# Per-tile destination ranges in place of whole chunks in the edge-count stage of a graph attention and expert kernel

## What was changed

Each edge tile has its own range of at most 38 destinations (`span`), and its pair one-hot covers this range alone, up to 380 columns. The columns run by destination first and source tile second (key = 10 x dst + source tile), so that a tile's range is one contiguous stretch, and a chunk boundary cuts it in two. The matmul of a tile and a chunk covers the part of the range that lies in the chunk. The matmul that begins a chunk writes PSUM with a stride of 10 elements, and `keep` reads PSUM so. There are 16 buffers of 500 columns in place of 8 of 1,000, and two VectorE operations fewer make the keys.

```diff
-    RO, RG, PG = 8, 2, 2
+    RO, RG, PG = 16, 2, 2
...
-    EC = NE // NC
+    EN = NE // N
     MARGIN = 250
     KC = NT * DC
-    SP = 512
...
-    met = [[c for c in range(NC) if -EC - MARGIN < c * EC - t * T < T + MARGIN] for t in range(ET)]
+    span = [[d for d in range(N) if -EN - MARGIN < d * EN - t * T < T + MARGIN] for t in range(ET)]
+    span = [(d[0], d[-1] + 1) for d in span]
+    met = [range(a // DC, (b - 1) // DC + 1) for a, b in span]
...
-    OR = at(o_h + 20480, [T, RO, 2, KC], F16)
+    OR = at(o_h + 20480, [T, RO, KC], F16)
...
             def keep(c):
                 act.wait_ge(s_cm, reach[c][1])
-                A(CT[:, :, c * DC:c * DC + DC], PS[0:T, c % 3, 0:KC].rearrange("p (i n) -> p i n", n=DC), ACT.Copy
+                A(CT[:, :, c * DC:c * DC + DC], PS[0:T, c % 3, 0:KC].rearrange("p (n i) -> p i n", n=DC), ACT.Copy
                   ).then_inc(s_ce, 1)
...
-            link(V.tensor_scalar(EQ[:, 0, :], EF[:, 0, :], 1.0 / T, 0.5 / T - 0.5, ALU.mult, ALU.add))
-            link(V.tensor_scalar(EQ[:, 1, :], EF[:, 1, :], 1.0 / DC, 0.5 / DC - 0.5, ALU.mult, ALU.add))
-            link(V.tensor_copy(EG[:, :, :], EQ[:, :, :]))
-            link(V.scalar_tensor_tensor(EK[:, 1, :], EG[:, 0, :], -float(T), EF[:, 0, :], ALU.mult, ALU.add))
-            link(V.scalar_tensor_tensor(EK[:, 0, :], EG[:, 1, :], float(SP - DC), EF[:, 1, :], ALU.mult, ALU.add))
-            V.scalar_tensor_tensor(EK[:, 0, :], EG[:, 0, :], float(DC), EK[:, 0, :], ALU.mult, ALU.add
+            link(V.tensor_scalar(EQ[:, :], EF[:, 0, :], 1.0 / T, 0.5 / T - 0.5, ALU.mult, ALU.add))
+            link(V.tensor_copy(EG[:, :], EQ[:, :]))
+            link(V.scalar_tensor_tensor(EK[:, 1, :], EG[:, :], -float(T), EF[:, 0, :], ALU.mult, ALU.add))
+            V.scalar_tensor_tensor(EK[:, 0, :], EF[:, 1, :], float(NT), EG[:, :], ALU.mult, ALU.add
                                    ).then_inc(s_keys, 1)
...
-                    c, w = met[t][0], len(met[t])
-                    V.tensor_scalar(OR[:, t % RO, 0:w, :], iok[:, 0:w, :], float(SP * c), KEY[:, t:t + 1], ALU.add,
+                    a, w = NT * span[t][0], NT * (span[t][1] - span[t][0])
+                    V.tensor_scalar(OR[:, t % RO, 0:w], iok[:, 0:w], float(a), KEY[:, t:t + 1], ALU.add,
                                     ALU.is_equal).then_inc(s_or, 1)
...
-                    for w, c in enumerate(met[t]):
+                    for c in met[t]:
                         place = PS[0:T, c % 3, 0:KC]
+                        lo, hi = max(span[t][0], c * DC), min(span[t][1], (c + 1) * DC)
+                        first = span[t][0]
                         if t == reach[c][0]:
...
-                            M(place.rearrange("p (i n) -> p i n", n=DC), idh[0:T, 0:T], CT[:, :, c * DC:c * DC + DC],
+                            M(place.rearrange("p (n i) -> p i n", n=DC), idh[0:T, 0:T], CT[:, :, c * DC:c * DC + DC],
                               start=True, stop=False)
-                        ins = M(place, OL[:, t, :], OR[:, t % RO, w, :], start=False, stop=t == reach[c][1] - 1)
+                        ins = M(place[:, NT * (lo - c * DC):NT * (hi - c * DC)], OL[:, t, :],
+                                OR[:, t % RO, NT * (lo - first):NT * (hi - first)],
+                                start=False, stop=t == reach[c][1] - 1)
                     ins.then_inc(s_cm, 1)
```

More of the change, by code:

```diff
@@ L69, in build @@
     NC = N // DC
-    EC = NE // NC
+    EN = NE // N
     MARGIN = 250
     KC = NT * DC
-    SP = 512
-    assert ET % 2 == 0 and KC <= SP and EC * NC == NE
-    met = [[c for c in range(NC) if -EC - MARGIN < c * EC - t * T < T + MARGIN] for t in range(ET)]
+    assert ET % 2 == 0 and KC <= 512 and EN * N == NE
+    span = [[d for d in range(N) if -EN - MARGIN < d * EN - t * T < T + MARGIN] for t in range(ET)]
+    span = [(d[0], d[-1] + 1) for d in span]
+    met = [range(a // DC, (b - 1) // DC + 1) for a, b in span]
     reach = [(min(t for t in range(ET) if c in met[t]), max(t for t in range(ET) if c in met[t]) + 1)
              for c in range(NC)]
-    assert all(1 <= len(m) <= 2 for m in met)
+    assert all(1 <= len(m) <= 2 and b - a <= DC for m, (a, b) in zip(met, span))
     assert all(reach[c][0] >= reach[c - 3][1] for c in range(3, NC))
@@ L107, in build @@
     EF = at(o_h + 20480 + 2048, [85, 2, 2 * T], F32)
-    EQ = at(o_h + 20480 + 4096, [85, 2, 2 * T], I32)
-    EG = at(o_h + 20480 + 6144, [85, 2, 2 * T], F32)
+    EQ = at(o_h + 20480 + 4096, [85, 2 * T], I32)
+    EG = at(o_h + 20480 + 6144, [85, 2 * T], F32)
     EK = at(o_h + 20480 + 8192, [85, 2, 2 * T], F32)
-    OR = at(o_h + 20480, [T, RO, 2, KC], F16)
+    OR = at(o_h + 20480, [T, RO, KC], F16)
     o = o_e
@@ L195, in build @@
     o_k = o_h + 20480 + 16000
-    iok = at(o_k, [T, 2, KC], F16)
+    iok = at(o_k, [T, KC], F16)
     iot = at(o_k + 2048, [T, T], F16)
@@ L774, in _ @@
                                              base=0, pattern=[[-1, 128]], channel_multiplier=1))
-            link(nc.gpsimd.iota(iok[:, :, :], [[SP, 2], [1, KC]], base=0, channel_multiplier=0,
+            link(nc.gpsimd.iota(iok[:, :], [[1, KC]], base=0, channel_multiplier=0,
                                 allow_small_or_imprecise_dtypes=True))
@@ L1191, in _ @@
             link(V.tensor_copy(EF[:, :, :], ED[:, :, :, :].rearrange("q s a p -> q s (a p)")))
-            link(V.tensor_scalar(EQ[:, 0, :], EF[:, 0, :], 1.0 / T, 0.5 / T - 0.5, ALU.mult, ALU.add))
-            link(V.tensor_scalar(EQ[:, 1, :], EF[:, 1, :], 1.0 / DC, 0.5 / DC - 0.5, ALU.mult, ALU.add))
-            link(V.tensor_copy(EG[:, :, :], EQ[:, :, :]))
-            link(V.scalar_tensor_tensor(EK[:, 1, :], EG[:, 0, :], -float(T), EF[:, 0, :], ALU.mult, ALU.add))
-            link(V.scalar_tensor_tensor(EK[:, 0, :], EG[:, 1, :], float(SP - DC), EF[:, 1, :], ALU.mult, ALU.add))
-            V.scalar_tensor_tensor(EK[:, 0, :], EG[:, 0, :], float(DC), EK[:, 0, :], ALU.mult, ALU.add
+            link(V.tensor_scalar(EQ[:, :], EF[:, 0, :], 1.0 / T, 0.5 / T - 0.5, ALU.mult, ALU.add))
+            link(V.tensor_copy(EG[:, :], EQ[:, :]))
+            link(V.scalar_tensor_tensor(EK[:, 1, :], EG[:, :], -float(T), EF[:, 0, :], ALU.mult, ALU.add))
+            V.scalar_tensor_tensor(EK[:, 0, :], EF[:, 1, :], float(NT), EG[:, :], ALU.mult, ALU.add
                                    ).then_inc(s_keys, 1)
             dve.wait_ge(s_const, 13)
-            link(V.scalar_tensor_tensor(EF[:, 0, :], EG[:, 1, :], float(EC), LIN[:, :, :].rearrange("q a p -> q (a p)"),
+            link(V.scalar_tensor_tensor(EF[:, 0, :], EF[:, 1, :], float(EN), LIN[:, :, :].rearrange("q a p -> q (a p)"),
                                         ALU.mult, ALU.subtract))
-            V.tensor_scalar(EF[:, 1, :], EF[:, 0, :], float(-EC - MARGIN), None, ALU.is_gt, ALU.add,
+            V.tensor_scalar(EF[:, 1, :], EF[:, 0, :], float(-EN - MARGIN), None, ALU.is_gt, ALU.add,
                             accum_out=FS[:, 0:1]).then_inc(s_cs, 1)
@@ L1294, in _ @@
                                             ALU.add, ALU.is_equal).then_inc(s_go, 1)
-                            V.tensor_scalar(OR[:, u, 0, :], iok[:, 0, :], 0.0, KEY[:, bass.ds(2 * t + u, 1)],
+                            V.tensor_scalar(OR[:, u, :], iok[:, :], 0.0, KEY[:, bass.ds(2 * t + u, 1)],
                                             ALU.add, ALU.is_equal).then_inc(s_go, 1)
@@ L1298, in _ @@
                     V.tensor_copy(CT[:, :, bass.ds(c * DC, DC)],
-                                  PS[0:T, 5, 0:KC].rearrange("p (i n) -> p i n", n=DC)).then_inc(s_gk, 1)
-                    V.tensor_scalar(KEY[:, :], KEY[:, :], -float(SP), None, ALU.add).then_inc(s_gk, 1)
+                                  PS[0:T, 5, 0:KC].rearrange("p (n i) -> p i n", n=DC)).then_inc(s_gk, 1)
+                    V.tensor_scalar(KEY[:, :], KEY[:, :], -float(KC), None, ALU.add).then_inc(s_gk, 1)
                     dve.wait_ge(s_gk, 2 * c + 2)
@@ L1816, in _ @@
                     pe.wait_ge(s_gk, 2 * c)
-                    M(PS[0:T, 5, 0:KC], ZT[:, :], iok[:, 0, :], start=True, stop=False)
+                    M(PS[0:T, 5, 0:KC], ZT[:, :], iok[:, :], start=True, stop=False)
                     with pe.Fori(0, ET // 2) as t:
@@ L1820, in _ @@
                             pe.wait_ge(s_go, c * (2 * ET) + 4 * t + 2 * u + 2)
-                            M(PS[0:T, 5, 0:KC], OG[:, u, :], OR[:, u, 0, :], start=False,
+                            M(PS[0:T, 5, 0:KC], OG[:, u, :], OR[:, u, :], start=False,
                               stop=False).then_inc(s_gu, 1)
-                    M(PS[0:T, 5, 0:KC], ZT[:, :], iok[:, 0, :], start=False, stop=True).then_inc(s_gd, 1)
+                    M(PS[0:T, 5, 0:KC], ZT[:, :], iok[:, :], start=False, stop=True).then_inc(s_gd, 1)
                 pe.wait_ge(s_gk, 2 * NC)
```

## The computation

```python
N = x.shape[0]
loops = jnp.arange(N, dtype=edge_index.dtype)
src = jnp.concatenate([edge_index[0], loops])
dst = jnp.concatenate([edge_index[1], loops])
h = jax.nn.elu(_gat_layer(x, src, dst, W1, att_src1, att_dst1, b1, concat=True))
out = _gat_layer(h, src, dst, W2, att_src2, att_dst2, b2, concat=False)
...
# in _gat_layer, for every edge:
e = jax.nn.leaky_relu(al_s[src] + al_d[dst], NEG_SLOPE)
m = jax.ops.segment_max(e, dst, num_segments=N)
ex = jnp.exp(e - m[dst])
denom = jax.ops.segment_sum(ex, dst, num_segments=N)
out = jax.ops.segment_sum(h[src] * (ex / denom[dst])[:, :, None], dst, num_segments=N)
```

## Baseline

| what | value |
|---|---|
| time, median of 3 runs | 1366.8 us (1366.4 to 1366.89) |
| profiled execution: own time / span | 1367.77 us / 1366.0 us |
| mean granted TensorE clock | 0.959 |
| busy: TensorE / VectorE / ScalarE / GpSimd | 91% / 66% / 45% / 12% |
| shares of the chain that ended last | PE 51%, DVE 27%, ACT 8%, issue 7%, DMA 4% |

### Its profile

How to read it: one execution, slowest core, us unless ns; L and a number is a source line. 1 busy time by engine, 2 the same in 40 slices (tenths; PEclk the granted TensorE clock), 3 DMA queues, 4 the chain that set the end, 5 groups by cost and what they waited for, 6 DMA issues and landing times.

```text
span 1366.0 us, 18379 instructions
## 1 busy us (share of the span) xinstructions
PE 1239.5 (91%) x7111; PEld 811.3 (59%) x7111; DVE 895.7 (66%) x1766; ACT 610.3 (45%) x1108; POOL 162.3 (12%) x144
## 2 busy tenths in 40 slices
PE   4997776987997999799989999999998889999996
PEld 3664443444544554455578888888654756666664
DVE  7989889989878987898724662444677333333440
ACT  5668434657435743596610662011321234444441
POOL 1000000000000000000000000400011834344322
PEclk9999997998998999999999999999799999999999
DMA  8243260343134312400655212512300487667532
GB/s 201 104 130 122 81 201 22 94 131 117 57 90 133 118 58 74 125 24 2 226 164 163 69 53 53 175 35 80 105 1 10 128 253 178 176 169 181 163 63 31
DMA packets 69922, 148.87 MB, mean 109 GB/s; under 512 B 10597, under 2 KB 34661, under 8 KB 69210
## 3 DMA queue, kind: packets, MB, share of 16 engines
q1 hardware_dynamic: 63179, 130.44, 31.3%
q0 software_dynamic: 6656, 17.26, 6.4%
HBM read 115.09 MB, written 34.59 MB: 110 GB/s over the span
## 4 chain that ended last, share of the span: by engine, by line
PE 51%; DVE 27%; ACT 8%; issue 7%; DMA 4%; POOL 2%; SPq 0%; POOLq 0%; DVEq 0%; ACTq 0%
PE PS L1727 44%; DVE sb L1359 4%; DVE sb L1380 3%; DVE sb L1278 3%; DVE sb L1395 2%; DVE sb L1388 2%; PE PS L1864 2%; DVE sb L1440 2%; DVE sb L1429 2%; DVE sb L1331 2%; DVE sb L1249 1%; PE PS L1769 1%; DVE sb L1447 1%; ACT sb L991 1%; ACT sb L981 1%
## 5 line engine op out<-in xcount | busy, mean ns | idle before, releaser
L1727 PE MATMUL PS<-sb,sb 128*125 128x384 f16 (+8 forms) x4404 | 784.6, 338 | 42.3 <-DVE sb L1254 23.7
L1727 PEld LDWEIGHTS PS<-sb,sb 128*125 128x125 f16 (+3 forms) x4404 | 541.8, 129 | 269.9 <-issue 59.8
L1864 PE MATMUL PS<-sb,sb 125*128 125x375 f16 (+1 forms) x1440 | 267.2, 347 | 0.0
L1864 PEld LDWEIGHTS PS<-sb,sb 125*128 125x128 f16 x1440 | 141.9, 99 | 122.0 <-issue 13.7
L981 ACT ACTIVATE sb<-sb 125x375 f32<-125x375 f32 (+1 forms) x150 | 81.5, 544 | 133.9 <-DVE sb L1380 133.5
L1571 DVE SCALAR_TENSOR_TENSOR sb<-sb,sb 128x2304 f16<-128x2304 f32 x27 | 68.8, 2558 | 89.4 <-ACT sb L1102 89.4
L795 POOL TENSOR_TENSOR sb<-sb,sb 125x768 f32<-125x768 f32 x10 | 18.0, 1841 | 845.5 <-DMA sb<-in_x_dram 845.5
L1380 DVE SCALAR_TENSOR_TENSOR sb<-sb,sb,sb 125x375 f32<-125x375 f32 (+1 forms) x150 | 95.4, 637 | 8.7 <-ACT sb L975 8.7
L975 ACT ACTIVATE sb<-sb,sb 125x375 f32<-125x375 f32 (+1 forms) x150 | 93.7, 628 | 4.8 <-DMA sb<-aa_d 4.8
L1395 DVE TENSOR_TENSOR sb<-sb,sb 125x375 f16<-125x375 f32 (+1 forms) x150 | 87.9, 586 | 0.1
L1388 DVE SCALAR_TENSOR_TENSOR sb<-sb,sb 125x375 f32<-125x375 f32 (+1 forms) x150 | 87.7, 585 | 0.1
(11 more groups left out here) (190 smaller groups left out, 1091.3 us busy)
## 6 DMA issues: line engine op xcount, KB each, us to landing
sb<-in_L_ffn_w_dram SPq DMA_DIRECT2D x24, 1152.0 KB, 5.6
sb<-in_L_gnn_W_dram SPq DMA_DIRECT2D x32, 384.0 KB, 4.2
sb<-xt_d SPq DMA_DIRECT2D x30, 375.0 KB, 4.4
sb<-mask_d SPq DMA_DIRECT2D x20, 546.9 KB
sb<-h_d SPq DMA_DIRECT2D x10, 1000.0 KB, 5.5
h_d<-sb SPq DMA_DIRECT2D x16, 375.0 KB, 4.0
sb<-aa_d SPq DMA_DIRECT2D x5, 1093.8 KB
h_d<-sb SPq DMA_DIRECT2D x8, 500.0 KB, 4.5
```

Source lines behind the costliest of these rows:

```text
L1727: ins = M(out_, lhs(a), rhs(b), start=first and a + b == 0, stop=last and a == 1)
L1864: ins = M(PS[:, t, 0:n], hb[:, i, pa, 128 * c:128 * c + 128], P[:, i, pb, lo:lo + n], start=i == 0 and pa + pb == 0, stop=i == NT - 1 and ...
```

## Measured

New time over old: 0.9899, so faster.

The changed kernel takes 1352.98 us (median of 4 runs, 1350.85 to 1354.86) against 1366.6 us before (a fourth run included): a ratio of 0.9899, 95% interval 0.9885 to 0.9913, or 13.6 us less. The predicted time was 1353 us. The runs after spread over 4.0 us, those of before over 0.7 us.

A forecast was written before the change was run, and what follows sets the result against it. VectorE was taken to bound the stretch behind the projections, alternating with TensorE before. About 11 us from one-hots and up to 8 from counting matmuls made 19, about 14 arriving: 1353 us, range 1346 to 1362.

The forecast's parts named there:

- VectorE bounds the work behind the projections: Behind the projections of head 0: VectorE is the bound, busy 10.00 of 10 us, TensorE 6.10, ScalarE 7.28.
- the two engines alternate before: Before that stretch, where projections and counts interleave: the bound alternates between VectorE and TensorE.
- VectorE's price, 0.23 us a one-hot and about 11 us saved: Pair one-hots on the chain: 380 columns take about 0.23 us; some 100 one-hots save about 11 us.
- TensorE's saving, up to 8 us: Counting matmuls on the chain: 17.1 us fall to about 8 or 9, as columns fall from some 840 to 380.
- Of 19 us, 14 arrive, the rest goes to ScalarE: Between about 35 and 161 us: about 14 of 19 us saved arrive; ScalarE, 73% busy, takes over part of the chain.
- its remote risk: Chunk copies and beginning matmuls: strided PSUM adds 14.5 us to ScalarE, about 1371 us; slower by over 0.2% at 0.04.

## Looking back

### Why the prediction was right, and where its terms were off

**The main cause: both engines' widths were on the path, each in its own stage.** With both widths put back and the rest of the change kept, the kernel took 1372.39 us, 1.0029 times the kernel before (1.0014 to 1.0045): the narrower range is the whole gain. Putting back VectorE's one-hots of 500 or 1,000 columns alone lost 9.6 of the 13.6 us; filling TensorE's counting matmuls up to 500 columns again alone, each by a partner whose sums nobody reads, lost 7.8 us. Either figure is uncertain by 3 to 4 us, so which of the two weighs more is not shown. Putting the buffers back from 16 to 8 lost nothing that shows (0.9880, 0.9843 to 0.9918, against 0.9899).

**That VectorE bounds the work behind the projections, and the two engines alternate before: right.** The table gives the end of the projection stage (VectorE's copy of the first row of scores) and the length of the stage behind it, up to the start of the last mask, in us, from the chains of the five traces, one of each kernel.

| kernel | projection stage ends | stage behind it |
|---|---|---|
| before | 103.35 | 58.45 |
| changed | 98.10 | 49.18 |
| changed, VectorE wide | 99.31 | 57.95 |
| changed, TensorE wide | 104.80 | 50.90 |
| changed, both wide | 105.42 | 60.71 |

VectorE's width moves mainly the second column, TensorE's mainly the first; each moves the other by 1 to 2 us. The five microseconds of the first column arise behind 73 us, where the groups of counting matmuls between two projections shrank, twelve of them from 2.54 to 1.22 us.

**VectorE's price, 0.23 us a one-hot and about 11 us saved: right.** Eight took 1.82 us, 0.23 us each (by the prediction's own figures some 100 of them save 11.7 us), and the width alone is worth 9.6 us (undone from the changed kernel) to 10.0 us (added to the kernel with both wide).

**TensorE's saving, up to 8 us: about right.** Twelve counting matmuls took 1.22 us against 2.54. The width alone is worth 7.8 to 8.2 us by the two comparisons; the partners that filled the columns up have a small cost of their own, since twelve pairs took about 2.66 us against 2.54 for twelve matmuls before.

**Of 19 us, 14 arrive, the rest goes to ScalarE: the number was right, the reason was not.** The kernel gained 13.6 us, and 14.5 us by its trace at the last mask, so the allowance of 5 us had the right size; that it did is luck, for other costs filled it. ScalarE does hold a stretch of the changed kernel's chain, 112 to 121 us; L932 makes masks, L895 source differences, L904 weights:

```profile
112.00 1.30 ACT sb L932
...
113.82 1.81 ACT sb L895 x7
...
115.74 2.99 ACT sb L895 x10
...
120.39 0.53 ACT sb L904
```

But VectorE worked through the same stretch, and ScalarE merely ended last. Two of VectorE's rows, with what it waited for in brackets (L1358 takes the maxima, L1239 splits weights), and the busy times from 104 to 147 us (after the length PE, PEld, DVE, ACT, POOL, then the granted clock) show it:

```profile
104.59 1.46 DVE L1358 CUSTOM_DVE_ANT_0 sb<-sb,sb 125x1250 bf16<-125x1250 f32 x1 [1.83 <-DMA sb<-al_d]
...
120.94 0.69 DVE L1239 SCALAR_TENSOR_TENSOR sb<-sb,sb 128x512 f16<-128x512 f32 x1 [0.19 <-ACT sb L904]
...
104.00:147.00 43.00, 28.41 (x214) 21.27 (x215) 42.21 (x122) 34.29 (x84) 0.00 (x0) 0.92 0.38 119
```

VectorE waited 0.19 us for ScalarE and was busy 42.21 of 43 us: it stayed the bound. The longer wait, 1.83 us, is for the row of scores, which goes out to device memory (`al_d`) and comes back by DMA. In the kernel before VectorE waited for neither; its wider one-hots lasted until the row was back. Its first maximum began 6.01 us after the projection stage ended (103.35 to 109.36), in the changed kernel 6.49 us after (98.10 to 104.59), so the narrower one-hots of that stretch brought nothing. The prediction left out this wait and two other costs.

The first of the two is the strided write of PSUM. The prediction named strided PSUM access only as its remote risk and put nothing for it into its sum. ScalarE's copies kept their time (580 to 582 ns), while the matmul that begins a chunk went from 0.22 to 0.42 us, 25 times, eight of them on the changed kernel's chain: 1.6 us.

Second, it took TensorE's clock as given. The changed kernel's chain has a group of 18 projection matmuls at 66.48 us that took 6.40 us, where the kernel before took 4.07 us for it at 68.67 us. The windows of the changed kernel around it, read in the same way:

```profile
58.00:62.00 4.00, 2.88 (x15) 1.67 (x13) 2.96 (x12) 3.35 (x5) 0.00 (x0) 1.00 0.00 0
62.00:66.00 4.00, 3.01 (x16) 2.06 (x16) 2.60 (x6) 4.00 (x13) 0.00 (x0) 0.80 0.23 92
66.00:70.00 4.00, 3.52 (x9) 1.97 (x10) 3.97 (x13) 4.00 (x13) 0.00 (x0) 0.50 0.06 22
```

TensorE was busy 2.88 and 3.01 of 4 us, with gaps of up to 1.3 us, and the granted clock then fell to 0.50, the lower of its two levels (1.2 GHz). In the kernel before TensorE was busy 4.00 of 4 us from 58 to 66 us and the clock stayed at 1.00; so it did in the run that filled the matmuls up again. But gaps alone don't bring the fall. With VectorE's wide one-hots put back and TensorE's matmuls left narrow, TensorE stood idle for longer, the clock stayed at 1.00, and the same group took 4.07 us:

```profile
62.00:66.00 4.00, 2.03 (x13) 1.18 (x13) 2.66 (x8) 4.00 (x7) 0.00 (x0) 1.00 0.00 0
66.00:70.00 4.00, 2.07 (x13) 1.30 (x12) 3.93 (x10) 4.00 (x13) 0.00 (x0) 1.00 0.25 98
```

```profile
69.05 4.07 PE PS L1726 x18
```

What brought the clock down at this place is therefore open. The fall ate 2.3 us (6.40 less 4.07), which is all of the lead that the changed kernel had there: the next counting matmul starts at 72.88 us, before at 72.73. A second fall lies behind the stage. The projection for head 1 that waits for its input begins at 164.51 us, 14.36 us earlier than before (178.87), takes 6.90 us where it took 5.76, and hands on 13.2 us. That is the lost microsecond between 14.5 us at the last mask and 13.5 us at the end.

Up to the last mask the wait for the row (1.8 us), the strided writes (1.6 us) and the clock (2.3 us) come to 5.7 us, an estimate from these rows; missing there are 4.5 us of the 19. Of the three only the strided write was taken away in a run of its own, and nothing was gained by it (below).

**What stays open.** The widths together are worth 17.8 us when they are added to a kernel that has the rest of the change; the kernel gained 13.6. How the 4 us between them (1.9 to 6.2) divide among the strided beginnings, the partners of the experiment, the waits and the clock isn't settled, nor what the two key operations fewer give by themselves. With a beginning that is contiguous on both sides, and the self loops left out, the matmul took 0.21 us again and yet the kernel took 1353.44 us (0.9892, 0.9858 to 0.9926). In its trace the clock fell more often: at 94.00 and 96.72 us the contiguous beginning took 0.36 and 0.42 us, and a later group of 18 matmuls 4.86 us against 3.89. That the clock returned the saving is read from these rows, not shown by a run of its own; a kernel that keeps TensorE filled without lying on the path wasn't tried.

The Trainium skill, page "TensorE: Matmul & The Clock Gate", section "The HAM clock gate", says that how busy the array has been decides between its two clock levels. The traces agree in part: 0.50 was granted behind gaps, and 1.00 where TensorE had none, but with VectorE's wide one-hots 1.00 was granted behind longer gaps too (busy 2.03 and 2.07 of 4 us).

### What to carry to other kernels

Where two engines take turns as the bound, as producer and consumer of the same one-hots, a cut in width has to reach both: VectorE's alone or TensorE's alone brought 6.0 or 4.2 us here (ratios 0.9956 and 0.9969), both together 13.6. Price each stage by its own engine, and then ask what the bound runs into when it is done earlier: here VectorE came to wait 1.8 us for a DMA that its longer one-hots had covered, and a group of projections ran at the lower clock and gave 2.3 us back. An engine that holds a stretch of the chain may have ended last by a hair: before it is called the new bound, read how long the old bound waited for it (0.19 us here). When a layout is turned to make one operand contiguous, look for the instruction that now runs across it; here it doubled.

### What the runs showed of the hardware

The same matmul of 500 columns took three different times by its access pattern, all at a granted clock of 1.00: with a contiguous PSUM write and runs of 50 contiguous elements in SBUF 0.22 us, with a PSUM write in steps of 40 bytes 0.42 us, with a contiguous write and an SBUF read in steps of 2,500 bytes 0.84 us. ScalarE's copy out of PSUM took 580 ns contiguous and 582 ns in steps of 40 bytes.

The Trainium skill, page "PSUM — Partial Sum Buffer", section "Specifications (TRN2)", warns that any non-contiguous access pattern slows matmuls significantly. The write at 0.42 us agrees; ScalarE's read shows that the same pattern needn't slow another engine.
